# Layer 0 of an attention network in another order, with its folds split and its idle products moved

### What does this kernel compute?

```python
x = x + _L0_conv_ref(_gn(x), ...)   # layer 0, x is (8, 192, 32, 32) f32
x = x + _L1_conv_ref(_gn(x), ...)   # layer 1: channel attention and depthwise convolutions
# layer 0
xh = jnp.roll(xh, (-SHIFT, -SHIFT), axis=(1, 2))
win = layernorm(win, ln1_g, ln1_b)                 # windows of 64 tokens, 192 channels
qkv = (win @ qkv_w + qkv_b).reshape(Bw, N, 3, HEADS, HEAD_DIM)
attn = jax.nn.softmax(jnp.einsum('bhnd,bhmd->bhnm', q, k), axis=-1)
out = jnp.einsum('bhnm,bhmd->bhnd', attn, v)       # 8 heads of 24
out = out @ proj_w + proj_b
h = layernorm(xh, ln2_g, ln2_b)
h = jax.nn.gelu(h @ mlp_w1 + mlp_b1, approximate=False) @ mlp_w2 + mlp_b2
```

### What does the change do?

The three lists are in another order. The fold of queries and keys is two folds, and that of layer 1 is made in two parts; folds claim their banks through `claim`, so that idle products could stand ahead of them. ScalarE, not VectorE, copies the tokens out of PSUM, after it has normalised them. ScalarE loads its table early and makes the upper part of the value weights later. VectorE makes the lower query weights ahead of the group norm's scaling, and gives the variances before the means. Idle products move: eight stand ahead of the first value product. A tile `filler` is set to one; in this diff no product reads it.

```diff
-KEEP_CLOCK = {("gn", 0): 2, ("in", 0, 0): 4, ("bk", 0, 0): 9, ("gn", 1): 10, ("in2", 0, 0): 10,
+KEEP_CLOCK = {("v", 0, 0): 8, ("in", 0, 0): 11, ("in", 1, 0): 2, ("bk", 0, 0): 5, ("gn", 1): 6, ("in2", 0, 0): 10,
               ("bkl", 0, 0): 5, ("proj", Q0, 0): 6, ("proj", VT, 0): 8}
+FILLERS = 6
+FOLD_WL = (range(0, 2), range(2, 5))
...
-PE_STEPS = [("fold", "qk"), ("in", 0), ("in", 1), ("bk", 0), ("fold", "v"), ("fold", "w1", 0), ("bk", 1), ("k", 0, 0),
-            ("k", 0, 1), ("q", 0, 0), ("q", 0, 1), ("k", 1, 0), ("S", 0, 3), ("S", 0, 2), ("k", 1, 1), ("S", 0, 0),
...
+PE_STEPS = [("in", 0), ("fold", "v"), ("fold", "k"), ("in", 1), ("bk", 0), ("fold", "q"), ("fold", "w1", 0),
+            ("q", 0, 0), ("k", 0, 1), ("k", 0, 0), ("q", 0, 1), ("bk", 1), ("S", 0, 3), ("S", 0, 0), ("S", 0, 2),
+            ("S", 0, 1), ("v", 0, 0), ("k", 1, 0), ("v", 0, 1), ("q", 1, 1), ("q", 1, 0), ("k", 1, 1), ("PT", 0, 1),
...
+            ("fold", "wl", 0), ("O", 1, 0), ("O", 1, 1), ("OT", 1, 0), ("bk2", 0), ("OT", 1, 1), ("xh", 1, 0),
...
+            ("hid", 1, 5), ("out", 0, 1), ("out", 1, 1), ("out", 1, 0), ("fold", "wl", 1)]
...
-                bank, what = ps.claim(pe, step), step[1]
+                bank, what = claim(step), step[1]
...
                 if kind == "v":
+                    bank = claim(step)
                     pe.wait_ge(s_split, split_at("wv"))
                     for kt in range(2):
                         ps.wait_taken(pe, ("bk", h, kt))
-                    bank = ps.claim(pe, step)
...
-                        act.wait_ge(kept, 2 * h + j + 1)
-                        normalise(ps.wait_full(act, use), nrm, h, j).then_inc(ps.freed(use), 1)
+                        normalise(ps.wait_full(act, use), nrm, h, j).then_inc(tokens_ready, 1)
+                    for j in range(2):
+                        bank = ps.bank(("in", h, j))
+                        copy(gtok[:, h, 2 * j:2 * j + 2, :], bank[:, 0:2 * C].rearrange("p (b c) -> p b c", b=2)).then_inc(ps.freed(("in", h, j)), 1)
...
+            act.wait_ge(s_zero, 1)
+            act.activation(table_probe[:, 1:2], neg_half[:, 0:1], ACT.Exp)
             act.wait_ge(c_first, 16)
-            for what in ("wq", "wk", "wv"):
+            for what in ("wq", "wk"):
                 upper_weights(what)
...
+            dve.memset(filler[:, :], 1.0).then_inc(s_filler, 1)
             group_stats(0)
```

More of the change, by code:

```diff
@@ L104, in rolled_pieces @@
     return [(r0, r1, row, c0, c1, col) for r0, r1, row in rows for c0, c1, col in ((0, W - SHIFT, SHIFT), (W - SHIFT, W, 0))]
-PE_STEPS = [("fold", "qk"), ("in", 0), ("in", 1), ("bk", 0), ("fold", "v"), ("fold", "w1", 0), ("bk", 1), ("k", 0, 0),
[6 rows of a table removed]
-            ("hid", 0, 2), ("hid", 0, 3), ("hid", 0, 4), ("hid", 0, 5), ("bk2", 1), ("out", 0, 0), ("hid", 1, 0),
-            ("hid", 1, 1), ("hid", 1, 2), ("hid", 1, 3), ("hid", 1, 4), ("hid", 1, 5), ("out", 0, 1), ("out", 1, 1),
-            ("out", 1, 0), ("fold", "wl")]
@@ L119 @@
-ACT_STEPS = [("in", 0), ("bk", 0), ("in", 1), ("bk", 1), ("upper", "w1"), ("qk", 0), ("upper", "wl"), ("S", 0, 3),
[4 rows of a table removed]
-             ("hid", 0, 2), ("hid", 0, 3), ("xh", 1, 1), ("hid", 0, 4), ("hid", 0, 5), ("bk2", 1), ("hid", 1, 0),
-             ("hid", 1, 1), ("hid", 1, 2), ("hid", 1, 3), ("hid", 1, 4), ("hid", 1, 5)]
-DVE_STEPS = [("fold", "qk"), ("lower", "wq"), ("lower", "wk"), ("in", 0), ("in", 1), ("bk", 0), ("fold", "w1", 0),
[4 rows of a table removed]
-             ("hid", 0, 2), ("hid", 0, 3), ("hid", 0, 4), ("hid", 0, 5), ("bk2", 1), ("out", 0, 0), ("hid", 1, 0),
-             ("hid", 1, 1), ("hid", 1, 2), ("hid", 1, 3), ("hid", 1, 4), ("hid", 1, 5), ("out", 0, 1), ("out", 1, 1),
-             ("out", 1, 0), ("fold", "wl")]
@@ L135 @@
-S_PAIRS = {(0, 0): 1, (0, 3): 2, (1, 2): 0, (1, 3): 1}
+PE_STEPS = [("in", 0), ("fold", "v"), ("fold", "k"), ("in", 1), ("bk", 0), ("fold", "q"), ("fold", "w1", 0),
[6 rows of a table added]
+            ("xh", 1, 1), ("hid", 0, 0), ("hid", 0, 1), ("hid", 0, 2), ("hid", 0, 3), ("hid", 0, 4), ("bk2", 1),
+            ("hid", 0, 5), ("out", 0, 0), ("hid", 1, 0), ("hid", 1, 1), ("hid", 1, 2), ("hid", 1, 3), ("hid", 1, 4),
+            ("hid", 1, 5), ("out", 0, 1), ("out", 1, 1), ("out", 1, 0), ("fold", "wl", 1)]
+ACT_STEPS = [("upper", "wv"), ("upper", "w1"), ("in", 0), ("bk", 0), ("in", 1), ("qk", 0), ("bk", 1), ("v", 0),
[4 rows of a table added]
+             ("xh", 1, 1), ("hid", 0, 2), ("hid", 0, 3), ("hid", 0, 4), ("bk2", 1), ("hid", 0, 5), ("probe", 0),
+             ("hid", 1, 0), ("hid", 1, 1), ("hid", 1, 2), ("hid", 1, 3), ("hid", 1, 4), ("hid", 1, 5)]
@@ L136 @@
+DVE_STEPS = [("in", 0), ("fold", "v"), ("fold", "k"), ("in", 1), ("bk", 0), ("lower", "wk"), ("fold", "q"), ("qk", 0),
[4 rows of a table added]
+             ("hid", 0, 0), ("hid", 0, 1), ("hid", 0, 2), ("hid", 0, 3), ("hid", 0, 4), ("hid", 0, 5), ("bk2", 1),
+             ("out", 0, 0), ("hid", 1, 0), ("hid", 1, 1), ("hid", 1, 2), ("hid", 1, 3), ("hid", 1, 4), ("hid", 1, 5),
+             ("out", 0, 1), ("out", 1, 1), ("out", 1, 0), ("fold", "wl", 1)]
+S_PAIRS = {(0, 2): 1, (0, 3): 0, (1, 0): 2, (1, 1): 3}
 LAST_QKV = [step for step in PE_STEPS if step[0] in ("q", "k", "v")][-1]
@@ L240, in swin_and_channel_attention @@
         shifts = sb("tail_shifts", [128, 3])
+        filler = sb("filler", [128, HT])
         gst_n = sb("gst_n", [128, 2, 3, 6])
@@ L360, in swin_and_channel_attention @@
         s_zero = sem("zeros_set")
+        s_filler = sem("filler_set")
         s_zero1 = sem("layer1_zeros_set")
@@ L367, in swin_and_channel_attention @@
         s_gl = sem("q_scale_ready")
-        kept = sem("tokens_kept")
+        tokens_ready = sem("tokens_at_hand")
         s_w2 = sem("w2_split")
@@ L383, in swin_and_channel_attention @@
         ln_ready = sem("ln_ready")
-        var_ready = sem("variances_ready")
+        var_ready, means_ready = sem("variances_ready"), sem("means_ready")
         nrm_ready = sem("tokens_normalised")
@@ L517, in group_scales, with layer_scales @@
                 gp.tensor_tensor(gnb[:, :], gnm[:, :], grs[:, :], ALU.mult).then_inc(gn_done, 1)
-            def layer_scales(n, h):
+            def layer_scales(n, h, layer=0):
                 for j in range(2):
@@ L525, in layer_scales @@
                     chain.wait()
+                    gp.wait_ge(means_ready, n + j - 1 - layer)
                     gp.tensor_tensor(nb[:, h, own], nm[:, h, own], rs[:, h, own], ALU.mult).then_inc(ln_ready, 1)
@@ L564, in _ @@
                     gp.memset(raw[t][:, 1:RP - 1, 0:RP:RP - 1], 0.0).then_inc(s_zero1, 1)
-                layer_scales(11 + 2 * h, h)
+                layer_scales(11 + 2 * h, h, 1)
             for n in range(2 * 8):
@@ L594, in mm, with claim @@
                 return pe.matmul(dst, lhsT, rhs, start=start, stop=stop, skip_group_check=True)
+            def claim(use):
+                bank = ps.claim(pe, use)
+                for _ in range(KEEP_CLOCK.get(use, 0)):
+                    mm(bank[:, 0:128], ident, ident)
+                return bank
             def fold(step):
-                bank, what = ps.claim(pe, step), step[1]
+                bank, what = claim(step), step[1]
                 e1, e2, el = ((vec[:, v:v + 1], shifts[:, n:n + 1]) for n, v in enumerate((V_E1, V_E2, V_EL)))
@@ L605, in fold @@
                 whole = slice(0, 128)
-                if what == "qk":
+                if what in ("q", "k"):
                     pe.wait_ge(s_shifts, 2)
@@ L609, in fold @@
                     for j in range(2):
-                        cols = slice(128 * j, 128 * j + 128)
-                        column(whole, j, wq_in, cols, e1)
-                        last = column(whole, 2 + j, wk_in, cols, e1)
+                        last = column(whole, j, {"q": wq_in, "k": wk_in}[what], slice(128 * j, 128 * j + 128), e1)
                 if what == "v":
@@ L621, in fold @@
                     pe.wait_ge(c_wl, 16)
-                    for t in PROJ:
+                    for t in FOLD_WL[step[2]]:
                         last = column(whole, t, wl_in, slice(128 * t, 128 * t + 128), el)
@@ L631, in fold @@
                 last.then_inc(ps.filled(step), 1)
[L633 to L639, removed]
             def group_sums(layer):
@@ L690, in l0 @@
                 if kind == "bk":
-                    to_channels("bk", h, nrm, lambda j: ps.wait_taken(pe, ("in", h, j)))
+                    to_channels("bk", h, nrm, lambda j: pe.wait_ge(tokens_ready, 2 * h + j + 1))
                 if kind in ("q", "k"):
@@ L1146, in _ @@
                 if hf == 1:
-                    ps.wait_taken(act, ("fold", "wl"))
+                    for i in range(2):
+                        ps.wait_taken(act, ("fold", "wl", i))
                     for due in PROJ_EARLY:
@@ L1306, in variances, with token_stats @@
                 own = slice(blocks[0], blocks[-1] + 1)
```

(22 more changed lines are left out.)

### What does the profiler show before the change?

The page is one execution under the profiler, slowest core; times in us unless marked ns, Lnnn a source line. Parts: engine busy times, 40 slices in busy tenths (PEclk is TensorE's granted clock), DMA queues, the critical chain, the costliest instruction groups (busy, mean ns, idle before and its releaser), DMA issues.

```text
span 189.9 us, 3842 instructions; the slowest of 8 cores (188.2 to 190.2 us)
## 1 busy us (share of the span) xinstructions
PE 172.0 (91%) x1454; PEld 126.2 (66%) x1454; DVE 139.1 (73%) x327; ACT 101.9 (54%) x212; POOL 78.3 (41%) x144
## 2 busy tenths in 40 slices
PE   0199899999999999999999789999999998999991
PEld 0198797789789988887898578874367333664220
DVE  0537956399988899697854838999999699939123
ACT  0086464527974968151003463679996977785000
POOL 8010599940803030006102700007997989970000
PEclk9999966999999999999999999999999999999998
DMA  4999100000000000000000000020219400000005
GB/s 135 287 319 306 45 5 0 5 0 3 3 0 3 0 3 0 0 2 0 0 3 0 0 0 0 3 66 3 59 40 203 98 3 2 0 0 0 0 0 166
DMA packets 2627, 8.38 MB, mean 44 GB/s; under 512 B 393, under 2 KB 542, under 8 KB 2610
## 3 DMA queue, kind: packets, MB, share of 16 engines
q1 hardware_dynamic: 2610, 8.15, 15.6%
HBM read 5.17 MB, written 0.79 MB: 31 GB/s over the span
## 4 chain that ended last, share of the span: by engine, by line
PE 78%; ACT 7%; DVE 7%; DMA 3%; issue 1%; POOL 1%; DVEq 0%; ACTq 0%
PE bank L594 70%; DMA X<-in_x 3%; PE bank L671 2%; PE bank L737 2%; DVE gst_n L1279 1%; DVE bst L1314 1%; PE bank L880 1%; ACT v_tokens L1018 1%; ACT nrm L1015 1%; PE bank L657 1%; DVE nc_tail L1341 1%; ACT hp L1207 1%; DVE image L1504 1%; DVE nc_lower L1341 1%; ACT q_tail L1018 1%
## 5 line engine op out<-in xcount | busy, mean ns | idle before, releaser
L594 PE MATMUL bank<-first_constants 128*128 128x128 f32 x108 | 15.3, 297 | 8.6 <-DMA first_constants<-in_first 8.6
L594 PEld LDWEIGHTS bank<-first_constants 128*128 128x128 f32 x108 | 13.9, 207 | 8.7 <-DMA first_constants<-in_first 8.6
L524 POOL TENSOR_TENSOR rs<-ve,neg_half 128x2 f32<-128x2 f32 x12 | 8.5, 705 | 25.5 <-DVE ve L1308 25.1
L575 POOL TENSOR_TENSOR image<-image,h 128x512 f32<-128x512 f32 x8 | 10.0, 1270 | 21.2 <-ACT h L1175 21.2
L1526 DVE SCALAR_TENSOR_TENSOR bank<-vt_padded,first_constants,bank 128x512 f32<-128x512 f32 x19 | 12.8, 744 | 0.0
L1097 ACT ACTIVATE hid<-bank,bias 128x512 f32<-128x512 f32 x12 | 8.1, 684 | 8.3 <-PE bank L594 8.1
L1504 DVE SCALAR_TENSOR_TENSOR image<-raw,first_constants,image 128x512 f32<-128x512 f32 x16 | 10.9, 745 | 0.1
L1015 ACT ACTIVATE h<-X,gnb,grs 128x512 f32<-128x512 f32 x2 | 1.5, 806 | 15.9 <-POOL gnb L517 15.9
L575 POOL TENSOR_TENSOR image<-image,hp 128x512 f32<-128x512 f32 x8 | 10.0, 1272 | 0.0
L585 POOL TENSOR_TENSOR hp_tail<-hp_tail,h 128x512 f32<-128x512 f32 x7 | 9.1, 1299 | 0.7
L594 PE MATMUL bank<-both,w1s 128*128 128x512 f32 x24 | 9.3, 390 | 0.0
(11 more groups left out here) (278 smaller groups left out, 532.8 us busy)
## 6 DMA issues: line engine op xcount, KB each, us to landing
late_constants<-in_late SPq DMA_DIRECT2D x1, 996.0 KB
w_in<-in_w SPq DMA_DIRECT2D x1, 768.0 KB, 10.2
wqkv_in<-in_wqkv SPq DMA_DIRECT2D x1, 704.0 KB, 7.8
wl_in<-in_wl SPq DMA_DIRECT2D x1, 640.0 KB, 14.1
v_edges<-v_padded SPq DMA_DIRECT2D x2, 315.0 KB, 5.3
v_edges<-v_padded SPq DMA_DIRECT2D x2, 288.0 KB, 3.7
X<-in_x SPq DMA_DIRECT2D x1, 512.0 KB, 5.9
out_y<-X SPq DMA_DIRECT2D x2, 256.0 KB, 2.1
```

The source lines that it names most:

```text
L524: chain.done(gp.tensor_tensor(rs[:, h, own], ve[:, h, own], neg_half[:, own], ALU.pow))
L575: gp.tensor_tensor(dst, dst, image(products[n % RING]), ALU.add).then_inc(taps_kq, 1)
L594: return pe.matmul(dst, lhsT, rhs, start=start, stop=stop, skip_group_check=True)
```

### How fast was the old version?

| | |
|---|---|
| time, median of 3 | 192.39 us (191.52 to 193.02) |
| profiled execution | 193.32 us, span of the slowest core 190.2 us (cores 188.2 to 190.2) |
| TensorE busy | 172.0 us, 91% of the span |
| VectorE, ScalarE, GpSimd busy | 139.1, 101.9, 78.3 us |
| chain that ended last | TensorE 78%, ScalarE 7%, VectorE 7%, DMA 3% |

### Faster or slower?

Run time went up by 0.85%.

The changed kernel takes 193.81 us (median of 8 runs) where the kernel before took 191.94 us beside it: ratio 1.0085, 95% interval 1.0053 to 1.0117. It is slower, by 0.85% after that ratio (the medians are 1.9 us apart); 191.4 us and a small gain were forecast.

What follows compares the result with a forecast made beforehand. The prediction took TensorE to bound layer 0, so gains must come from the start or the layer's boundary. Its terms, -2.5 + 1.9 + 0.9 - 1.3 = -1.0 us, gave 191.4 us, range 188.3 to 195.0.

Steps and rivals of the forecast that it cites:

- The start: Kernel start: eleven idle products raise the clock some 6 us sooner, folds probably let it fall once more; -2.5 us.
- Eight idle products ahead of the value product: Saturated stretch of layer 0: eight added idle products at 0.232 us each are paid, +1.9 us.
- TensorE bounds layer 0, so what moves between VectorE and ScalarE is free: Layer 0 from the first key product: TensorE's added work is paid, work only moved between VectorE and ScalarE costs nothing.
- Two columns of the last fold in the middle: Saturated stretch: two of five columns of the last fold, 8 passes of 20, cost +0.9 us.
- The boundary: Layer boundary: six idle products behind three columns, instead of ten, end by the time VectorE's sums are ready; -1.3 us.
- The way to the other side that was named: Start: clock falls, folds run slow, nothing gained or 2 us lost, about 195 us; slower by over 1% given 0.26.

### Why was the prediction wrong?

The kernel became slower by 0.85% (ratio 1.0085; medians 193.81 and 191.94 us), and a small gain, to 191.4 us, was forecast. The main cause is TensorE's clock at the start: the gain that should have paid for the added idle products was lost because the narrow folds between the start's transposes and the query products, 36 one-column passes where there had been 20, let the granted clock fall to half twice on the core that sets the time, and once before. With the same folds made 128 columns wide and nothing else altered, the kernel took 190.95 us beside 192.68 us before, faster than before by 0.84%. The kernel before was not run with wide folds, so how much of that gain is owed to the new order is open.

The stretches named below: "group sum to score" runs from the first sum of the group norm to the first product of queries and keys, "score to hidden" from there to the first MLP product, "sums to first transpose" from the end of layer 1's group statistics to layer 1's first transpose.

- **The start, forecast at -2.5 us: the step that failed.** The prediction said that eleven idle products would raise the clock early and that the folds would let it fall once more, which would cost 1.5 of 4 us. The first half was right: the quick rate came at about 17 us instead of 24 on the slowest cores. But on seven of eight cores of the profiled run the clock fell twice, to 0.50 at about 22 to 24 us, after sixteen one-column passes, and again at 28 to 30 us, after twenty more. Group sum to score took 24.41 us on the slowest core against 25.58, and 1.13 us of the difference is a key product that only moved: nothing was gained. On the one core with a single fall it took 21.73 us, 2.7 us less than the 24.45 us that the kernel before took without that key product, and the span was 188.7 us instead of 191.1 to 192.2. So one fall was worth about what was forecast, and the forecast failed on the number of falls. With wide folds there was none, and the stretch took 20.4 to 21.6 us on all cores.
- **How often it falls differs from core to core.** Four profiled runs had this same start: the changed kernel, and the changed kernel with the eight idle products left out, with layer 1's fold whole at the end, or with VectorE's weight split later. On 20 of their 32 cores the clock fell twice ahead of the scores and group sum to score took 23.7 to 24.7 us; on 12 it fell once and the stretch took 21.7 to 22.0 us. The slowest core sets the time, and in each of the four it had fallen twice. In each of the eight runs of the changed kernel four to seven of the eight cores, the slowest among them, had a mean granted clock of 0.973 to 0.982, and the others 0.988 or more.
- The Trainium skill's page "TensorE: Matmul & The Clock Gate", Part 1, says: "the default state is throttled, and activity releases the throttle". The trace agrees with the release: idle products took 0.228 us a pass at the start and 0.12 at the boundary. It shows as well that a gapless queue of matmuls was not enough to keep it: TensorE's busy time is 2.00 of 2.00 us through the first fall. The same section calls the warm-up run-variable; here the number of falls varied as well, and cores of one run differ by 2.7 us in the start.
- **Eight idle products ahead of the value product, forecast at +1.9 us: right as the kernel stands.** They took 1.80 us. Without them score to hidden fell from 34.9 to 33.2 us on six of eight cores and the kernel took 192.40 us beside 192.68. The clock stayed at 1.00 there without them.
- **"TensorE bounds layer 0, so what moves between VectorE and ScalarE is free": right in part.** The idle products were paid in full. But between the scores and the hidden products TensorE, which had no wait there before, waited 0.65 us in the changed kernel, and VectorE's share of the chain that ended last went from 7% to 20%. With wide folds and without the idle products the kernel took 190.77 us, hardly less than 190.95: TensorE was then further ahead and waited for scores and their exponentials, and score to hidden took 34.0 to 34.6 us instead of 33.2. Savings that were 1.8 us and 3.2 us by themselves (0.9994 and 0.9916 against 1.0085, of 192 us) would add to 5.0 us and were 3.4 us together (0.9909).
- **Two columns of the last fold in the middle, forecast at +0.9 us: wrong as a price of those passes.** With them back at the end the stretch stayed at 34.9 us, as TensorE's waits grew from 0.65 to 1.33 us. Score to hidden did cost 0.9 us (1.3 us on the slowest core) beyond the key product and the idle products, but neither this nor moving VectorE's split of layer 1's weights back to its old place (34.3 to 34.9 us, and 0.4 us lost behind it) recovered it; what holds it is open.
- **The boundary, forecast at -1.3 us: right.** Sums to first transpose went from 5.09 to 3.90 us.
- **Not forecast:** the MLP stretch grew by 0.6 us; 0.23 us of it is a wait of TensorE for the upper part of a hidden tile from VectorE, which the kernel before does not have, and the rest no run isolates. The rest of layer 1 fell from 79.48 to 78.81 us on the slowest cores. This is not owed to the change as far as the traces show: four cores of the kernel before had 78.8 to 78.9 us too, and the four with 79.5 to 79.8 had the clock at 0.81 near 124 to 128 us.

The sum by the slowest cores: +0.25 (start of the group sums) - 1.17 + 4.24 + 0.60 - 1.19 - 0.09 - 0.67 = +2.0 us, 192.2 against 190.2. The way to the other side that was named, a clock that does not stay up with the folds on the path so that the start gains nothing, is what happened, with one difference: the folds themselves ran at the quick rate (sixteen passes in 1.77 us), and what stood behind them was slow. It was given too little weight.

### What carries over to other kernels?

When idle products are placed to raise TensorE's clock, look at what comes after them: here sixteen and twenty one-column passes undid it although TensorE was busy for 2.00 and 1.94 of the 2.00 us around the two falls. Read the granted clock by small stretches on every core, not only the profiled one, and try the narrow work wider at the same number of passes (20.4 to 21.6 us instead of 24 here) before adding idle work. Eight idle products on a saturated TensorE were paid in full here (1.80 us), but once the wide folds had brought TensorE ahead of VectorE, leaving them out gave hardly anything (190.77 us against 190.95).

### What did the runs show of the hardware?

- At the quick rate twenty passes took as long with 128 columns as with one (2.36 and 2.35 us), sixteen others 2.22 instead of 1.77 us, all with the same weights, but the clock fell to 0.50 after the narrow ones and stayed at 1.00 after the wide ones.
- The column of the granted clock reads 1.00 from the span's start, while the idle passes still ran at 0.228 us each. From its first fall on it agrees with the durations.
- VectorE's two weight splits took 3.06 us when GpSimd's splits ran at the same time, and 1.67 us after them. GpSimd's last one took 1.60 us in the first case and 0.99 us in the second. The Trainium skill's page "SBUF — State Buffer", section "SBUF: two separate sides", says that the two engines share a pair of ports under an exclusive lock; the trace agrees in that both were slowed. With the pair moved behind GpSimd's splits and back at 1.67 us the kernel was no faster (194.18 us beside 192.31 before).

The changed kernel's pair, VectorE and then GpSimd (timeline of core 7):

```profile
57.48 3.06 DVE L1331 SCALAR_TENSOR_TENSOR wls<-wl_in,first_constants,wls 128x640 fp32r<-128x640 f32 x2
```

```profile
56.50 1.82 POOL L557 TENSOR_TENSOR w_lower<-late_constants,w_upper 128x768 fp32r<-128x768 f32 x1
58.27 1.60 POOL L558 TENSOR_TENSOR w_tail<-late_constants,w_tail 128x384 fp32r<-128x384 f32 x1
```
